# Turning the second of four pieces instead of the last, in a routed mixture kernel on one core

## The chip, the cores and the metric

The kernel runs on one core of a Trainium2 chip. The metric is the device time of one execution in microseconds (us). Before the change the median of three runs is 585.45 us (584.56 to 586.2).

## What is computed

x holds 64 images of 128 channels by 2048 columns, in float32. Each image b has an index into 16 matrices of 128 by 128. The output adds three terms:

```
y      = einsum('bct,bcd->bdt', x, weights[condition])   # per image, (64, 128, 2048)
flat   = y.reshape(8192, 2048)                           # a token is a row (b, d) of 2048 values
scores = softmax(flat @ router_weight.T + router_bias)   # 64 experts
w8     = the 8 largest scores of a token, the rest 0
out    = x + flat * sum(w8) + w8 @ expert_bias           # expert_bias is (64, 2048)
```

## The kernel before, in words

Two images form a pair; there are 32 pairs. Everything large is done in products of float32 values split into a high and a low part (fp32r), so each tile is cast once to its high part (by ScalarE) and subtracted once to get its low part (by VectorE or GpSimd).

The router product is reordered: since the logits are (x^T W) times the router, the kernel first forms z = x times router for a pair, and then multiplies z with the image's matrix. For that x has to be turned, columns into partitions. The 2048 columns of an image are four pieces of 512. A **slot** v = 0 to 7 of a step handles piece n = v // 2 of image r = v % 2 of the pair.

A **step** i works on three pairs at a time, in software pipelining; `steps` (L188) writes out the prologue (steps 0 to 3), a loop of 7 rounds of 4 steps, and two closing steps:

- `new`, pair i: turn x and route it. `transposes` (L279, TensorE) turns a tile of 128 by 512 by four matmuls with the identity into one of four PSUM banks `xt_ps`; `xt_high` (L404, ScalarE) casts it, `xt_low` (L498, VectorE) subtracts; `route` (L297, TensorE) multiplies both parts with the router into `zt_ps`, one piece of both images at a time. The route of the last piece is done in slot 0 of the next step.
- `mid`, pair i-1: the logits and the eight experts. `zt_copy` (ScalarE, slot 1), `turn_z` (TensorE, slot 1), `z_sum` (L516, VectorE, slot 2), `score` (L323, TensorE, slot 3, waits for z_sum), `add_bias` and `top` (VectorE, slot 3), `exponentials` (ScalarE, slot 4), `keep` (L542, VectorE, slot 5), `norm` (ScalarE, slot 6), `turn_kept` (L333, TensorE, slot 7), `kept_high` (ScalarE) and `kept_low` (L553, VectorE) in slot 7. Also `x_high` (L415, ScalarE) and `x_low` (L642, GpSimd) split x for the projection.
- `old`, pair i-2: `project` (L342, TensorE), five matmuls a slot into one of two banks `p_ps`, the fourth with kept_t_hi and the fifth with kept_t_lo; `finish` (L559, VectorE) combines p_ps and x into the output, and SP stores halves of it. Projection v waits until slot v-2 is finished (L348), since there are two banks.

One of the four pieces is not turned by TensorE. SP loads it a second time in another layout (`load_turned`, L227, four DMAs of 128 KB a pair), in which groups of 32 partitions hold 32 channels and the columns of a run of 128. A transpose of VectorE in blocks of 32 by 32 (`relay`, L504) then gives the turned tile in the PSUM bank. Before, this is the last piece, n = 3, slots 6 and 7; `relay` for slot v + 2 is the last thing that VectorE does in slots v = 4 and 5 (L614). The columns of that piece come out in another order within the piece, and the router's columns are taken in the same order at the start (L366 to L372).

The order of work on each engine is that of its `step` function, written by hand, and the engines meet in semaphores. VectorE's order in a slot is: xt_low, kept_low (7), z_sum (2), add_bias (3), keep (5), finish, top (3), relay. TensorE's is: transposes, score (3), turn_kept (7), project, turn_z (1), route. All DMAs are in SP's queue: in the loop, for pair i, the load of its image 0, its turned piece, two half stores of an image of pair i-3, the load of its image 1, and two half stores of the other image (L263 to L269).

Of the kernel before, what the change touches and what calls it, by code (L numbers as in the profile page):

```python
# [40 lines left out]
P = 128  # L41
PIECE = 512
LOWEST = -3.0e38
XRING = 8
UNROLL = 4
RELAID = 1


def adaln_router(nc, x, condition, weights, router_weight, router_bias, expert_bias, out):
    B, C, T = x.shape  # L50
    S, _, D = weights.shape
    E = router_weight.shape[0]
    PIECES = T // PIECE
# [2 lines left out]
    TB = T // P  # L56
    HALF = T // 2
    PH = PIECES // 2
    PLAIN = PIECES - RELAID
    RUN = RELAID * P  # L60
    GROUPS = C // 32
    LOOPS = B // 2 // UNROLL - 1
    assert C == P and D == P and E == 64 and B % (2 * UNROLL) == 0 and PIECES == 4
# [1 line left out]
    with ExitStack() as ctx:  # L65
# [142 lines left out]
        @block.sync  # L208
        def _(sp):
            def load(m, o, r):  # L210
                b = 8 * m + 2 * o + r

                wait(sp, finished, PIECES * (b - XRING + 1))
                place = (2 * o + r) % XRING
                sp.dma_start(x_sb[:, place, :], x[b, :, :]).then_inc(x_loaded[place], 16)  # L215

            def store(m, o, r):
                b = 8 * m + 2 * o + r
                for h in range(2):

                    sp.wait_ge(finished, PIECES * b + PH * (h + 1))
                    sp.dma_start(out[b, :, h * HALF:(h + 1) * HALF],
                                 out_sb[:, r, h * HALF:(h + 1) * HALF]).then_inc(out_stored[r], 16)

            x_pairs = x.rearrange("(i r) (g c) t -> i c (r g) t", r=2, c=32)

            def load_turned(m, o):  # L227
                i = 4 * m + o
                wait(sp, relaid_in_ps, 2 * RELAID * (i - 1))
                for a in range(GROUPS):  # L230
                    t0 = PLAIN * PIECE + a * RUN
                    sp.dma_start(x_turn[32 * a:32 * (a + 1), o % 2, :, :, :].rearrange("p r g s -> p (r g) s"),
                                 x_pairs[i, :, :, t0:t0 + RUN]).then_inc(x_turn_loaded[o % 2], 16)

            sp.dma_start(router_sb, router_weight).then_inc(router_loaded, 16)

            for h, landed in ((0, first_half_loaded), (1, x_loaded)):
                if h == 1:
                    load_turned(0, 0)
                for r in range(2):  # L240
                    cols = slice(h * HALF, (h + 1) * HALF)
                    sp.dma_start(x_sb[:, r, cols], x[r, :, cols]).then_inc(landed[r], 16)
            sp.dma_start(cond_sb[:, :], condition).then_inc(cond_loaded, 16)
            sp.dma_start(w_all, weights.rearrange("s c d -> c s d")).then_inc(w_loaded, 16)
            load(0, 1, 0)
            load(0, 1, 1)
            load_turned(0, 1)
            sp.dma_start(bias_sb[:, :], router_bias.to_broadcast([P, E])).then_inc(bias_loaded, 16)
            for r in range(2):
                sp.dma_start(expert_sb[r * E:(r + 1) * E, :], expert_bias).then_inc(expert_loaded, 16)  # L250
            load(0, 2, 0)
            load(0, 2, 1)
            load_turned(0, 2)
            sp.wait_ge(router_in_ps, 1)

            for r in range(2):
                load(0, 3, r)
                if r == 0:  # L260
                    load_turned(0, 3)
                store(0, 0, r)
            with sp.Fori(0, LOOPS) as m:  # L263
                for i in range(UNROLL, 2 * UNROLL):
                    for r in range(2):
                        load(m, i, r)
                        if r == 0:
                            load_turned(m, i)
                        store(m, i - 3, r)  # L269
            for o in range(1, UNROLL):  # L270
                for r in range(2):
                    store(LOOPS, o, r)
            for s in out_stored:
                sp.wait_ge(s, 16 * B)
# [3 lines left out]
        def _(pe):  # L278
            def transposes(m, o, v):  # L279


                r, n = v % 2, v // 2
                if n >= PLAIN:
                    return
                if first(m, o) and n == 0:
                    pe.wait_ge(first_half_loaded[r], 16)
                if n == (PH if first(m, o) else 0):
                    pe.wait_ge(x_loaded[(2 * o + r) % XRING], loads(m, o, r))

                wait(pe, xt_lo_ready, SLOTS * (4 * m + o) + v - 3)  # L290
                for q in range(BLOCKS):
                    c0 = n * PIECE + q * P
                    last = pe.transpose(xt_ps[v % 4][:, q * P:(q + 1) * P],  # L293
                                        x_sb[:, (2 * o + r) % XRING, c0:c0 + P], ident[:, :])
                last.then_inc(xt_in_ps, 1)
# [69 lines left out]
            pe.wait_ge(router_loaded, 16)  # L365
            for t in range(TB):  # L366
                q = t % (TB // 2)
                if t < PLAIN * BLOCKS:
                    block_of_router = router_sb[:, t * P:(t + 1) * P]
                else:  # L370
                    j = t - PLAIN * BLOCKS
                    block_of_router = router_sb[:, PLAIN * PIECE:T].rearrange("e (k j) -> e j k", k=P)[:, j, :]  # L372
                last = pe.transpose(p_ps[t // (TB // 2)][:, q * E:(q + 1) * E], block_of_router, ident[0:E, 0:E])
            last.then_inc(router_in_ps, 1)

# [27 lines left out]
        def _(act):  # L403
            def xt_high(m, o, v):  # L404
                r, n = v % 2, v // 2
                i = 4 * m + o
                if n < PLAIN:
                    act.wait_ge(xt_in_ps, 2 * PLAIN * i + v + 1)
                else:
                    act.wait_ge(relaid_in_ps, 2 * RELAID * i + v - 2 * PLAIN + 1)  # L410
                wait(act, routed, PIECES * i + n - 1)
                act.copy(xt_hi[:, n % 2, :, r, :],  # L412
                         xt_ps[v % 4][:, :].rearrange("p (q c) -> p q c", c=P)).then_inc(xt_hi_ready, 1)
# [83 lines left out]
        def _(dve):  # L497
# [5 lines left out]

            def relay(m, o, v):  # L504

                r, k = v % 2, v // 2 - PLAIN
                i = 4 * m + o
                if v == 2 * PLAIN:
                    dve.wait_ge(x_turn_loaded[o % 2], 16 * GROUPS * (2 * m + o // 2 + 1))
                wait(dve, xt_lo_ready, SLOTS * i + v - 3)  # L510
                dve.transpose(xt_ps[v % 4][:, :].rearrange("p (q g c) -> p q g c", g=GROUPS, c=32),  # L511
                              x_turn[:, o % 2, r, :, :].rearrange("p g (c q) -> p q g c", c=32)[
                                  :, k * BLOCKS:(k + 1) * BLOCKS, :, :]
                              ).then_inc(relaid_in_ps, 1)

            def z_sum(m, o):  # L516
# [63 lines left out]
            def step(m, j, new, mid, old):  # L580
                i = UNROLL + j
                for v in range(SLOTS):

                    if i == 1 and v == 0:
                        dve.wait_ge(w_all_hi_ready, 1)
                        dve.tensor_tensor(w_all_hl[:, 1, :, :], w_all, w_all_hl[:, 0, :, :].bitcast(F32),
                                          ALU.subtract).then_inc(w_all_ready, 1)
                    if i == 1 and v == 5:
                        dve.wait_ge(expert_hi_ready, 1)
                        dve.tensor_tensor(expert_hl[E:2 * E, :], expert_sb[E:2 * E, :],  # L590
                                          expert_hl[E:2 * E, :].bitcast(F32),
                                          ALU.subtract).then_inc(expert_ready, 1)
                    if new:
                        xt_low(m, i, v)
                    if mid and v == 7:
                        kept_low(m, i - 1)
                    if mid and v == 2:
                        z_sum(m, i - 1)
                    if mid and v == 3:
                        if i == 1:  # L600
                            dve.wait_ge(bias_loaded, 16)
                        add_bias(m, i - 1)

                        dve.wait_ge(logits_ready, 4 * m + i)
                    if mid and v == 5:
                        keep(m, i - 1)
                    if old:
                        if i == 2 and v == 0:
                            dve.wait_ge(w_all_ready, 1)
                            dve.wait_ge(expert_ready, 1)  # L610
                        finish(m, i - 2, v)
                    if mid and v == 3:
                        top(m, i - 1)
                    if new and 2 * PLAIN <= v + 2 < SLOTS:  # L614
                        relay(m, i, v + 2)

            steps(dve, step)
# [68 lines left out]
```

## Time and profile before

| what | value |
|---|---|
| median of the runs | 585.45 us |
| the profiled execution | 586.3 us, its span 584.4 us |
| TensorE (PE) busy | 552.6 us, 95% of the span |
| VectorE (DVE) busy | 478.1 us, 82% |
| ScalarE (ACT) busy | 365.1 us, 62% |
| GpSimd (POOL) busy | 381.3 us, 65% |
| TensorE's granted clock | 0.988 in the mean; 1.00 from 130 us to the end |
| DMA queue | 153.67 MB, 80.8% of the 16 engines' span |

The page of the profile is one execution seen by the hardware profiler. Busy times of TensorE overlap from one matmul to the next, so its 95% says that it is rarely empty and not that it works at its peak. In the timelines each row is one instruction or a merged run of them (x4): start, duration, engine, line, operation, output and inputs, count, and in brackets the idle time ahead of it. PEld is the load of weights into TensorE, which runs beside its matmuls.

### The profile page before, as it was taken

Reading aid. Unit: us, or ns where it says so; the run is one execution under the profiler, and the core shown is the slowest. Engines: PE = TensorE matmul, PEld = TensorE weight load, DVE = VectorE, ACT = ScalarE, POOL = GpSimd, SP = SyncE. Lnnn points to the kernel's source line nnn. Section 1 sums busy time; section 2 is a strip of 40 time slices with the busy share of each in tenths; the row PEclk is TensorE's granted clock in tenths of the full one; section 3 lists DMA queues with packets and bytes.
Section 4 is the critical chain, followed back from the end, with each engine's and each line's share of the span. In section 5 each row is a group of like instructions: output and inputs, shape, how many; then the busy total and the mean of one; then the engine's idle time right before and its main releaser. Section 6 shows DMA issues by size and latency. Waiting matters only on the chain.

```text
span 584.4 us, 12814 instructions
## 1 busy us (share of the span) xinstructions
PE 552.6 (95%) x3344; PEld 474.0 (81%) x3344; DVE 478.1 (82%) x1060; ACT 365.1 (62%) x773; POOL 381.3 (65%) x391
## 2 busy tenths in 40 slices
PE   5629999999999999999999999999999999999997
PEld 4528778888888888888888888888888888888865
DVE  3767898888888888888888888888888888888874
ACT  3465566766667676666767666676766667676652
POOL 0245757666776766677676667767666776766676
PEclk9959999999999999999999999999999999999999
DMA  8983778898888889888888988888898888889235
GB/s 253 305 271 122 228 250 271 285 322 255 282 257 282 265 279 318 259 264 267 279 273 278 311 270 270 257 282 266 282 307 253 280 270 272 275 282 310 120 146 214
DMA packets 63682, 153.86 MB, mean 263 GB/s; under 512 B 5362, under 2 KB 38130, under 8 KB 55538
## 3 DMA queue, kind: packets, MB, share of 16 engines
q1 hardware_dynamic: 63666, 153.67, 80.8%
q8 instruction: 7, 0.11, 0.1%
q14 instruction: 9, 0.07, 0.0%
HBM read 86.54 MB, written 67.11 MB: 263 GB/s over the span
## 4 chain that ended last, share of the span: by engine, by line
PE 89%; DVE 4%; SPq 3%; DMA 2%; issue 1%; ACT 1%; ACTq 0%; DVEq 0%
PE zt_ps L306 19%; PE xt_ps L293 13%; PE p_ps L354 12%; PE p_ps L359 11%; PE p_ps L356 10%; PE p_ps L355 10%; PE p_ps L360 10%; PE scores_ps L329 2%; DMA out_sb<-L_ffn_expert_bias 2%; PE scores_ps L338 1%; SPq L215 1%; PE scores_ps L320 1%; DVE out_sb L568 1%; DVE e_kept L547 1%; DVE xt_ps L511 1%
## 5 line engine op out<-in xcount | busy, mean ns | idle before, releaser
L649 POOL TENSOR_TENSOR x_lo<-x_sb,x_hi 128x512 fp32r<-128x512 f32 x256 | 327.1, 1302 | 156.4 <-ACT x_hi L420 155.7
L501 DVE TENSOR_TENSOR xt_lo<-xt_ps,xt_hi 128x512 fp32r<-128x512 f32 x256 | 173.7, 679 | 78.6 <-ACT xt_hi L412 78.5
L412 ACT CAST xt_hi<-xt_ps 128x512 fp32r<-128x512 f32 x256 | 149.7, 585 | 139.2 <-PE xt_ps L293 136.6
L568 DVE SCALAR_TENSOR_TENSOR out_sb<-p_ps,w_sum,x_sb 128x512 f32<-128x512 f32 x256 | 188.4, 736 | 11.4 <-PE p_ps L360 9.7
L420 ACT CAST x_hi<-x_sb 128x1024 fp32r<-128x1024 f32 x128 | 134.0, 1048 | 0.2 <-PE p_ps L360 0.2
L306 PE MATMUL zt_ps<-xt_hi,router_hl 128*128 128x256 f32 x512 | 129.0, 284 | 0.7 <-DVE xt_lo L501 0.7
L306 PE MATMUL zt_ps<-xt_lo,router_hl 128*128 128x256 f32 x512 | 128.7, 284 | 0.0
L354 PE MATMUL p_ps<-x_hi,w_hl 128*128 128x512 f32 x256 | 119.7, 468 | 2.6 <-issue 0.5
L293 PE MATMUL xt_ps<-ident,x_sb 128*128 128x128 f32 x768 | 116.5, 276 | 4.0 <-DMA x_sb<-x 4.0
L359 PE MATMUL p_ps<-expert_hl,kept_t_hi 128*128 128x512 f32 x256 | 104.1, 407 | 0.0
L306 PEld LDWEIGHTS zt_ps<-xt_hi,router_hl 128*128 128x128 f32 x512 | 97.7, 191 | 6.8 <-DVE xt_lo L501 1.2
L293 PEld LDWEIGHTS xt_ps<-ident,x_sb 128*128 128x128 f32 x768 | 92.3, 142 | 12.5 <-DMA x_sb<-x 4.6
L306 PEld LDWEIGHTS zt_ps<-xt_lo,router_hl 128*128 128x128 f32 x512 | 98.0, 191 | 5.0
L356 PE MATMUL p_ps<-x_hi,w_hl 128*128 128x512 f32 x256 | 101.1, 395 | 0.0
L355 PE MATMUL p_ps<-x_lo,w_hl 128*128 128x512 f32 x256 | 100.8, 394 | 0.0
L360 PE MATMUL p_ps<-expert_hl,kept_t_lo 128*128 128x512 f32 x256 | 100.4, 392 | 0.0
L511 DVE STREAM_TRANSPOSE xt_ps<-x_turn 128x512 f32<-128x512 f32 x64 | 71.8, 1122 | 0.0
L359 PEld LDWEIGHTS p_ps<-expert_hl,kept_t_hi 128*128 128x128 f32 x256 | 48.2, 188 | 20.0 <-DVE kept_t_lo L555 10.2
L354 PEld LDWEIGHTS p_ps<-x_hi,w_hl 128*128 128x128 f32 x256 | 48.6, 190 | 13.2 <-issue 10.6
L356 PEld LDWEIGHTS p_ps<-x_hi,w_hl 128*128 128x128 f32 x256 | 48.2, 188 | 11.1
L360 PEld LDWEIGHTS p_ps<-expert_hl,kept_t_lo 128*128 128x128 f32 x256 | 48.3, 189 | 9.9
L355 PEld LDWEIGHTS p_ps<-x_lo,w_hl 128*128 128x128 f32 x256 | 49.0, 192 | 1.3
(41 smaller groups left out, 357.4 us busy)
## 6 DMA issues: line engine op xcount, KB each, us to landing
out<-out_sb SPq DMA_DIRECT2D x128, 512.0 KB, 3.8
x_sb<-x SPq DMA_DIRECT2D x62, 1024.0 KB, 6.5
x_turn<-x SPq DMA_DIRECT2D x128, 128.0 KB, 6.1
x_sb<-x SPq DMA_DIRECT2D x4, 512.0 KB, 7.4
out_sb<-L_ffn_expert_bias SPq DMA_DIRECT2D x2, 512.0 KB, 9.2
x_sb<-L_ffn_router_weight SPq DMA_DIRECT2D x1, 512.0 KB, 5.5
bias_sb<-L_ffn_router_bias SPq DMA_DIRECT2D x1, 32.0 KB, 9.4
cond_sb<-itok_B SPq DMA_DIRECT2D x1, 0.2 KB
```

The lines of the kernel that those rows point to most:

```text
L293: last = pe.transpose(xt_ps[v % 4][:, q * P:(q + 1) * P], x_sb[:, (2 * o + r) % XRING, c0:c0 + P], ident[:, :])
L306: last = pe.matmul(zt_ps[:, 0:2 * P], router_hl[:, t, :, :].rearrange("p a e -> p (a e)"), xt[:, n % 2, q, :, :].rearrange("p r c -> p (r ...
L354: pe.matmul(acc, w[:, 0, :], x_hi[:, r, cols], start=True, stop=False)
L355: pe.matmul(acc, w[:, 0, :], x_lo[:, r, cols], start=False, stop=False)
L356: pe.matmul(acc, w[:, 1, :], x_hi[:, r, cols], start=False, stop=False)
L359: pe.matmul(acc, kept_t_hi[:, o % 2, r, :], expert_hl[:, cols], start=False, stop=False)
L360: pe.matmul(acc, kept_t_lo[:, o % 2, r, :], expert_hl[:, cols], start=False, stop=True).then_inc(p_ready, 1)
L412: act.copy(xt_hi[:, n % 2, :, r, :], xt_ps[v % 4][:, :].rearrange("p (q c) -> p q c", c=P)).then_inc(xt_hi_ready, 1)
L420: act.copy(x_hi[:, r, cols], x_sb[:, (2 * o + r) % XRING, cols]).then_inc(x_hi_ready, 1)
L501: dve.tensor_tensor(xt_lo[:, n % 2, :, r, :], xt_ps[v % 4][:, :].rearrange("p (q c) -> p q c", c=P), xt_hi[:, n % 2, :, r, :].bitcast(F32) ...
L568: dve.scalar_tensor_tensor(out_sb[:, r, cols], p_ps[n % 2][:, :], w_sum[:, o % 2, r:r + 1], x_sb[:, (2 * o + r) % XRING, cols], ALU.mult, ...
L649: pool.tensor_tensor(x_lo[:, r, cols], x_sb[:, (2 * o + r) % XRING, cols], x_hi[:, r, cols].bitcast(F32), ALU.subtract).then_inc(x_lo_read ...
```

## The change

The turned piece becomes the second, n = 1 (TURNED = 1), slots 2 and 3. SP loads columns 512 to 1023 in the second layout instead of columns 1536 to 2047. TensorE transposes in slots 0, 1, 4, 5, 6 and 7; VectorE calls `relay` for slots 2 and 3 at the end of slots 0 and 1. The counts in the semaphore waits and the router's columns follow. RELAID, a number of pieces that was 1, is gone.

```diff
-RELAID = 1
+TURNED = 1
...
-    PLAIN = PIECES - RELAID
-    RUN = RELAID * P
+    PLAIN = PIECES - 1
+    RUN = P
...
             def load_turned(m, o):
                 i = 4 * m + o
-                wait(sp, relaid_in_ps, 2 * RELAID * (i - 1))
+                wait(sp, relaid_in_ps, 2 * (i - 1))
                 for a in range(GROUPS):
-                    t0 = PLAIN * PIECE + a * RUN
+                    t0 = TURNED * PIECE + a * RUN
...
             for h, landed in ((0, first_half_loaded), (1, x_loaded)):
-                if h == 1:
-                    load_turned(0, 0)
                 for r in range(2):
                     cols = slice(h * HALF, (h + 1) * HALF)
                     sp.dma_start(x_sb[:, r, cols], x[r, :, cols]).then_inc(landed[r], 16)
+                if h == 0:
+                    load_turned(0, 0)
...
             def transposes(m, o, v):
...
-                if n >= PLAIN:
+                if n == TURNED:
                     return
...
-                if t < PLAIN * BLOCKS:
+                if t // BLOCKS == TURNED:
+                    block_of_router = router_sb[:, TURNED * PIECE:(TURNED + 1) * PIECE].rearrange(
+                        "e (k j) -> e j k", k=P)[:, t % BLOCKS, :]
+                else:
                     block_of_router = router_sb[:, t * P:(t + 1) * P]
...
             def xt_high(m, o, v):
...
-                if n < PLAIN:
-                    act.wait_ge(xt_in_ps, 2 * PLAIN * i + v + 1)
+                if n == TURNED:
+                    act.wait_ge(relaid_in_ps, 2 * i + v - 2 * TURNED + 1)
                 else:
-                    act.wait_ge(relaid_in_ps, 2 * RELAID * i + v - 2 * PLAIN + 1)
+                    act.wait_ge(xt_in_ps, 2 * PLAIN * i + (v if n < TURNED else v - 2) + 1)
...
             def relay(m, o, v):
 
-                r, k = v % 2, v // 2 - PLAIN
+                r = v % 2
                 i = 4 * m + o
-                if v == 2 * PLAIN:
+                if v == 2 * TURNED:
                     dve.wait_ge(x_turn_loaded[o % 2], 16 * GROUPS * (2 * m + o // 2 + 1))
                 wait(dve, xt_lo_ready, SLOTS * i + v - 3)
...
-                    if new and 2 * PLAIN <= v + 2 < SLOTS:
+                    if new and (v + 2) // 2 == TURNED:
                         relay(m, i, v + 2)
```

## Rows read from the trace of the kernel before

**Rows 1.** The page's chain that ended last: share of the span by engine.

```profile
PE 89%; DVE 4%; SPq 3%; DMA 2%; issue 1%; ACT 1%; ACTq 0%; DVEq 0%
```

**Rows 2.** Waits: engine, line, whom it waited for; us, times, longest.

```profile
PEld p_ps L354 <- issue: 10.6, 35, 0.5
PEld p_ps L359 <- DVE kept_t_lo L555: 10.2, 31, 0.4
```

**Rows 3.** Timeline of TensorE, one steady step: start us, us, engine, line, operation.

```profile
301.61 0.60 PE L293 MATMUL xt_ps<-ident,x_sb 128*128 128x128 f32 x4
302.26 0.49 PE L354 MATMUL p_ps<-x_hi,w_hl 128*128 128x512 f32 x1
...
303.69 0.28 PE L306 MATMUL zt_ps<-xt_hi,router_hl 128*128 128x256 f32 x1
...
304.64 0.60 PE L293 MATMUL xt_ps<-ident,x_sb 128*128 128x128 f32 x4
305.00 0.48 PE L354 MATMUL p_ps<-x_hi,w_hl 128*128 128x512 f32 x1
...
306.24 0.38 PE L320 MATMUL scores_ps<-ident,zt_sb 128*128 128x128 f32 x2
...
317.29 0.38 PE L338 MATMUL scores_ps<-ident,kept_twice 128*128 128x128 f32 x2
317.43 0.48 PE L354 MATMUL p_ps<-x_hi,w_hl 128*128 128x512 f32 x1
```

**Rows 4.** Timeline of VectorE, the same step and the next.

```profile
301.41 0.72 DVE L568 SCALAR_TENSOR_TENSOR out_sb<-p_ps,w_sum,x_sb 128x512 f32<-128x512 f32 x1
...
302.66 0.40 DVE L555 TENSOR_TENSOR kept_t_lo<-scores_ps,kept_t_hi 128x256 fp32r<-128x256 f32 x1
...
305.90 0.69 DVE L501 TENSOR_TENSOR xt_lo<-xt_ps,xt_hi 128x512 fp32r<-128x512 f32 x1 [0.93 <-ACT xt_hi L412]
306.50 0.74 DVE L568 SCALAR_TENSOR_TENSOR out_sb<-p_ps,w_sum,x_sb 128x512 f32<-128x512 f32 x1
...
308.32 0.41 DVE L519 TENSOR_REDUCE z_sb<-scores_ps 128x128 f32<-128x256 f32 x1
...
316.15 0.75 DVE L568 SCALAR_TENSOR_TENSOR out_sb<-p_ps,w_sum,x_sb 128x512 f32<-128x512 f32 x1
316.82 1.14 DVE L511 STREAM_TRANSPOSE xt_ps<-x_turn 128x512 f32<-128x512 f32 x1
317.87 0.66 DVE L501 TENSOR_TENSOR xt_lo<-xt_ps,xt_hi 128x512 fp32r<-128x512 f32 x1
```

**Rows 5.** Timeline of VectorE: z_sum of steps 2, 4 and 31.

```profile
49.99 0.41 DVE L519 TENSOR_REDUCE z_sb<-scores_ps 128x128 f32<-128x256 f32 x1
...
86.61 0.41 DVE L519 TENSOR_REDUCE z_sb<-scores_ps 128x128 f32<-128x256 f32 x1
...
547.14 0.41 DVE L519 TENSOR_REDUCE z_sb<-scores_ps 128x128 f32<-128x256 f32 x1
```

**Rows 6.** Timeline of VectorE: keep's second instruction, steps 3 and 17.

```profile
76.03 1.30 DVE L547 SCALAR_TENSOR_TENSOR e_kept<-e_all,e_rest 128x64 f32<-128x64 f32 x1
...
315.78 0.22 DVE L547 SCALAR_TENSOR_TENSOR e_kept<-e_all,e_rest 128x64 f32<-128x64 f32 x1
```

**Rows 7.** Timeline of GpSimd: x_lo beside them.

```profile
75.84 2.63 POOL L649 TENSOR_TENSOR x_lo<-x_sb,x_hi 128x512 fp32r<-128x512 f32 x2 [2.60 <-ACT x_hi L420]
...
315.85 7.69 POOL L649 TENSOR_TENSOR x_lo<-x_sb,x_hi 128x512 fp32r<-128x512 f32 x6 [2.36 <-ACT x_hi L420]
```

**Rows 8.** Timeline of VectorE in the drain: z_sum.

```profile
562.56 0.41 DVE L519 TENSOR_REDUCE z_sb<-scores_ps 128x128 f32<-128x256 f32 x1
```

**Rows 9.** Timeline of TensorE in the drain: score.

```profile
563.12 0.63 PE L329 MATMUL scores_ps<-z_sb,w_sb 128*128 128x64 f32 x4
```

**Rows 10.** Timeline of ScalarE: xt_high of slot 5.

```profile
314.24 0.59 ACT L412 CAST xt_hi<-xt_ps 128x512 fp32r<-128x512 f32 x1 [0.39 <-PE xt_ps L293]
```

**Rows 11.** The page's DMA issues: count, KB each, us to landing.

```profile
x_turn<-x SPq DMA_DIRECT2D x128, 128.0 KB, 6.1
```

More of the change, by code:

```diff
@@ L367, in _ @@
                 q = t % (TB // 2)
-                if t < PLAIN * BLOCKS:
+                if t // BLOCKS == TURNED:
+                    block_of_router = router_sb[:, TURNED * PIECE:(TURNED + 1) * PIECE].rearrange(
+                        "e (k j) -> e j k", k=P)[:, t % BLOCKS, :]
+                else:
                     block_of_router = router_sb[:, t * P:(t + 1) * P]
-                else:
-                    j = t - PLAIN * BLOCKS
-                    block_of_router = router_sb[:, PLAIN * PIECE:T].rearrange("e (k j) -> e j k", k=P)[:, j, :]
                 last = pe.transpose(p_ps[t // (TB // 2)][:, q * E:(q + 1) * E], block_of_router, ident[0:E, 0:E])
@@ L511, in relay @@
                 dve.transpose(xt_ps[v % 4][:, :].rearrange("p (q g c) -> p q g c", g=GROUPS, c=32),
-                              x_turn[:, o % 2, r, :, :].rearrange("p g (c q) -> p q g c", c=32)[
-                                  :, k * BLOCKS:(k + 1) * BLOCKS, :, :]
+                              x_turn[:, o % 2, r, :, :].rearrange("p g (c q) -> p q g c", c=32)
                               ).then_inc(relaid_in_ps, 1)
```

## The prediction, made before the changed kernel was seen

> **What bounds the kernel now.** I read the views from coarse to fine. The chain of waits comes first: TensorE holds 89% of the chain that ended last [rows 1]. So only time in which TensorE stands moves the end. The table of waits says where it stands: 35 times ahead of the first matmul of a projection (10.6 us) and 31 times ahead of the matmul with kept_t_hi (10.2 us), both of them once a step [rows 2]. Then the start of one step in TensorE's timeline, from the transposes of slot 0 at 301.61 [rows 3]. Transposes cost 0.36 us when a projection follows (304.64 to 305.00) and a projection 1.24 (305.00 to 306.24). In slot 0 the transposes take 0.65 (301.61 to 302.26) and the projection 1.43 (302.26 to 303.69), so TensorE loses 0.29 + 0.19 = 0.48 us there. A step takes 17.06 us (from the z_sum at 86.61 to that at 547.14 it is 27 steps, 460.53 us [rows 5]), so without waits it would take about 16.6. VectorE's timeline names the causes [rows 4]. The first projection needs slot 6 of the step before finished: that starts at 301.41 and lasts 0.72, and the matmul starts 0.13 later. The matmul with kept_t_hi needs kept_low, which starts at 302.66 and lasts 0.40. Both are late because VectorE is behind at the end of a step: it turns two tiles in slots 4 and 5, each for 1.05 us (316.82 to 317.87 in the next step).
>
> Last, the spacing of the 30 full steps (2 to 31, with all three kinds of work). From 49.99 to 86.61 there are two steps in 36.62 us, 2.5 more than 2 x 17.06 [rows 5]. In them the second instruction of keep took 1.30 us (at 76.03) where it takes 0.22 later, and GpSimd's x_lo had started 0.19 before it, at 75.84 [rows 6, 7].
>
> **The change, part by part.** TensorE does the same matmuls. Two groups of four transposes leave slots 2 and 3 and come into slots 6 and 7, so the 16.6 us stay. ScalarE's casts are the same. The DMAs have the same count and size and stand at the same places in SP's queue: the start issues first halves, turned piece, second halves, as before. VectorE's two turns move from the end of slots 4 and 5 to the end of slots 0 and 1. In front of each in the queue is the finish of its slot; behind the second stand xt_low of slot 2 and then z_sum, for which TensorE's score waits in slot 3.
>
> *What goes.* Take the start of slot 0's transposes in the next step as 0. TensorE starts the transposes of slot 7 about 1.8 before (0.4, turn_kept 0.14, projection 1.24 [rows 3]), so xt_low of slot 7 starts at -0.55 (1.26 behind its transposes, as 304.64 to 305.90 shows [rows 3, 4]), kept_low 0.60 later at about 0, and is ready at 0.45; the weight load of kept_t_hi wants it at about 0.9. The transposes of slot 6 start 2.55 before those of slot 7, the projection 0.36 later at -4.0, finish 1.50 behind it (305.00 to 306.50) at -2.5; it is wanted at 0.36. So both waits of slot 0 go: 30 x 0.47 = -14.1 us. Bounds: 0 (if VectorE stays late) and -14.4.
>
> *What comes.* I time everything from T1, the start of slot 1's transposes.
> VectorE: xt_low of slot 1 starts at T1 + 1.26, finish 0.60 later (305.90 to 306.50), the turn 0.67 later (316.15 to 316.82), xt_low of slot 2 1.05 later, z_sum 0.60 later: T1 + 4.18 [rows 4]. In the drain z_sum starts at 562.56 and score at 563.12, 0.56 later, and score waits for it there [rows 8, 9]. So score can start at T1 + 4.74.
> TensorE: transposes 0.36, projection 1.24, turn_z 0.14 (as turn_kept, 317.29 to 317.43), projection 1.24, route 0.95 (303.69 to 304.64), and then score, with no transposes ahead of it any more: T1 + 3.93 [rows 3].
> So score waits 0.81 us, say 0.80, in each of 30 steps: +24.0 us. Before, z_sum started at 308.32, T1 + 3.68, and TensorE had two more groups of transposes ahead of score, so it did not wait. The first turn (slot 0) doesn't add to it: from the start of the step xt_low starts at about 1.3, finish at 1.9, the turn at 2.6 and ends at 3.65, and xt_low of slot 1 cannot start before 2.55 + 1.26 = 3.8. That margin is only 0.15. Bounds of the wait: 0.5 if each of the five spacings is 0.06 too long, 1.1 if each is as much too short; I take the sum, since every term is a row.
> Behind score nothing new binds: add_bias, finish and top come later in the step, but slots 4 and 5 have no turns now, so VectorE is idle again ahead of xt_low of slot 5.
>
> *The contended keep.* keep's instructions read two SBUF operands. In steps 1 to 3 x_lo starts before the second of them. In the steady step it is the other way round by a hair: 315.78 against 315.85 [rows 6, 7]. Now xt_low of slot 5 no longer waits for a turn: it starts 0.62 behind the start of ScalarE's xt_high (0.62 is 1.26 less the 0.64 from transposes to cast; here 314.24 [rows 10]), and the second e_kept 0.73 later, at xt_high + 1.35, against x_lo at xt_high + 1.61. So the block goes in steps 2 and 3: -2.5 us. In step 1 one turn stands ahead of keep, and behind keep comes turn_kept, which ends the prologue; the turn is gone from there, and all behind it comes 1.0 us earlier. Bounds of the two together: 0 and -4.7 (a block of 1.2 in step 1 gone too).
> The Trainium skill (SBUF — State Buffer, "Who interferes with whom") says that a VectorE instruction with two SBUF inputs contends with a GpSimd instruction that reads SBUF, and that whichever issues first keeps the other out for the whole instruction. The trace agrees: the 1.30 us at 76.03 end with the first x_lo. By that rule a flipped order of the two would be a cost in every step, which is the second rival.
>
> *Waits on the data.* The turned piece is needed four slots earlier. It lands 6.1 us after its issue in the median [rows 11], and SP issues it early in the step before its own, so by that some 8 us of the 17 are left. In the prologue a turn may wait for it, beside the load of the expert weights, for which all stand there: cost 0, up to +2 if that cover is thinner than it looks.
>
> **Sum.** +24.0 - 14.1 - 2.5 - 1.0 = +6.4 us. The profiled execution has a span of 584.4 and took 586.3, so it would be 592.7; it lies 0.85 above the median of the runs, 585.45. On the median: 591.9 us.
>
> **Rivals.**
> 1. *Faster: z_sum is in time.* If the wait of score is s, the time is 591.9 - 30 x (0.80 - s): it is no change at s = 0.59, 576.9 at s = 0.3, and 567.9 at s = 0. For it: both waits of slot 0 do go, and VectorE has idle time in slot 1 (0.93 us ahead of xt_low [rows 4]) and the next two. Against it: that idle time can't be used, since the turn of slot 1 stands between an xt_low that can't be earlier and z_sum, and TensorE reaches score two groups of transposes earlier than before.
> 2. *Slower still: keep is blocked in every step.* Place: keep in slot 5, if x_lo starts before it. Price: keep ends 1.1 us later, kept_low too, and the wait ahead of kept_t_hi comes back at about 0.4 a step (12 us), and the 2.5 us are not won: 606 us. It decides from a keep that is 0.26 us later than I have it.
> 3. *The turned piece is late in each step.* It would stop xt_low of slot 1, and every 0.1 us late is 3 us. Against it: the 8 us of cover, and no wait of a turn for a DMA in the table of waits; a tenth of a step late, 1.7 us, would be 643 us.
> 4. *No change that can be measured*, by an s near 0.59, where gain and loss cancel: 585.4.
>
> **Chances.** Forecast 0.76, rival 1 0.14, rivals 2 and 3 together 0.03, rival 4 0.07. The predicted time is the forecast's, 591.9; its own range is 588.9 to 594.9 (0.1 us a step). To leave out no more than 2 in 10 I reach to 585.5, over most of rival 4, and to 596. Within 0.3% (1.8 us) is about what a measurement of this kernel can't tell from no change. Faster 0.14, same 0.07, slower 0.79.
>
> **What would show it.** In the changed profile: a step of 17.4 us; a wait of TensorE on VectorE's z_sum ahead of score, some 30 times, about 0.8 each and the largest of TensorE's; the waits ahead of the first projection and of kept_t_hi gone; no e_kept of 1.3 us from step 2 on; VectorE idle ahead of xt_low in slots 4 and 5. If score does not wait, or a step is under 17.2, I am wrong in "what comes"; if the waits of slot 0 are still there, in "what goes". A long e_kept in later steps is rival 2, a turn that waits for a DMA in the loop rival 3.

## The result, and the profile after

The changed kernel took 594.01 us in the median of four runs (592.05 to 594.1), against 585.78 for the kernel before (584.56 to 586.2, four runs). That is 8.2 us slower; 6.4 us slower, 591.9 us, was forecast. The ratio, estimated from all the runs and not from the two medians, is 1.0134, with a 95% interval of 1.0114 to 1.0154. The profiled execution is the shortest of the four, 592.05 us with a span of 590.1, against 584.4 before. In a second set, five runs gave 592.62 us against 586.76 (eight runs), 5.9 us slower and 1.0102 times as long (1.0070 to 1.0133).

The page after: busy times of the engines, and the chain that ended last by engine. The chain answers to [rows 1].

```profile
PE 548.3 (93%) x3344; PEld 478.1 (81%) x3344; DVE 478.2 (81%) x1060; ACT 367.6 (62%) x773; POOL 379.5 (64%) x391
...
PE 73%; DVE 14%; issue 5%; ACT 4%; DMA 1%; SPq 1%; POOL 0%; POOLq 0%; DVEq 0%; ACTq 0%
```

TensorE held 89% of the chain before and 73% now. VectorE has 14%, with nearly the same busy time as before (478.2 us, 478.1 before): it does the same work, but TensorE waits for it.

The table of waits after, to be read against [rows 2]: engine, line, whom it waited for; us in total, times, longest.

```profile
PE scores_ps L329 <- DVE z_sb L518: 17.7, 30, 0.6
...
PEld p_ps L354 <- issue: 1.8, 6, 0.5
...
PEld p_ps L359 <- DVE kept_t_lo L554: 0.2, 1, 0.2
```

The two waits of slot 0 have fallen from 10.6 and 10.2 us to 1.8 and 0.2. In their place there is one that the kernel before did not have: score on z_sum, 30 times, one in each full step.

One step in TensorE's timeline, to be read against [rows 3]: the transposes and the first projection of slot 0, the transposes of slot 1, score and the projection behind it, and the transposes of the next step.

```profile
303.07 0.60 PE L293 MATMUL xt_ps<-ident,x_sb 128*128 128x128 f32 x4
303.43 0.48 PE L354 MATMUL p_ps<-x_hi,w_hl 128*128 128x512 f32 x1
...
305.62 0.60 PE L293 MATMUL xt_ps<-ident,x_sb 128*128 128x128 f32 x4
...
310.29 0.63 PE L329 MATMUL scores_ps<-z_sb,w_sb 128*128 128x64 f32 x4 [0.59 <-DVE z_sb L518]
310.73 0.48 PE L354 MATMUL p_ps<-x_hi,w_hl 128*128 128x512 f32 x1
...
320.48 0.60 PE L293 MATMUL xt_ps<-ident,x_sb 128*128 128x128 f32 x4
```

And in VectorE's: xt_low and finish of slot 1, the second turn, xt_low of slot 2, z_sum; finish of slot 6 and kept_low at the end; the next z_sum. It answers to [rows 4, 5].

```profile
306.88 0.69 DVE L501 TENSOR_TENSOR xt_lo<-xt_ps,xt_hi 128x512 fp32r<-128x512 f32 x1
307.48 0.74 DVE L567 SCALAR_TENSOR_TENSOR out_sb<-p_ps,w_sum,x_sb 128x512 f32<-128x512 f32 x1
308.14 1.10 DVE L511 STREAM_TRANSPOSE xt_ps<-x_turn 128x512 f32<-128x512 f32 x1
309.15 0.67 DVE L501 TENSOR_TENSOR xt_lo<-xt_ps,xt_hi 128x512 fp32r<-128x512 f32 x1
309.74 0.40 DVE L518 TENSOR_REDUCE z_sb<-scores_ps 128x128 f32<-128x256 f32 x1
...
318.16 0.74 DVE L567 SCALAR_TENSOR_TENSOR out_sb<-p_ps,w_sum,x_sb 128x512 f32<-128x512 f32 x1
...
320.53 0.41 DVE L554 TENSOR_TENSOR kept_t_lo<-scores_ps,kept_t_hi 128x256 fp32r<-128x256 f32 x1
...
327.15 0.40 DVE L518 TENSOR_REDUCE z_sb<-scores_ps 128x128 f32<-128x256 f32 x1
```

The step is 17.41 us long (303.07 to 320.48, and 309.74 to 327.15), where it was 17.06. From T1 = 305.62 VectorE needs 1.26 + 0.60 + 0.66 + 1.01 + 0.59 = 4.12 us to z_sum, and score starts 0.55 behind it, at T1 + 4.67. In slot 0 the first projection follows its transposes after 0.36 us, as elsewhere. No step is longer: from the z_sum of step 2, at 48.65, to that of step 31, at 553.41, there are 504.76 us in 29 intervals of 17.41 (497.15 us before, in uneven ones).

The spans differ by 5.75 us: 7.61 more between those two z_sum, 1.34 less ahead of them, 0.52 less behind.

### The profile page after: what moved, and what is told of

It is laid out like the page before. It is cut to its first block, busy times and chain, and to the rows that moved or that the text cites. A ratio compares the mean times of both kernels' runs of the same rounds, so it can differ in the third digit from the quotient of the medians.

```text
span 590.1 us, 12813 instructions
## 1 busy us (share of the span) xinstructions
PE 548.3 (93%) x3344; PEld 478.1 (81%) x3344; DVE 478.2 (81%) x1060; ACT 367.6 (62%) x773; POOL 379.5 (64%) x391
## 4 chain that ended last, share of the span: by engine, by line
PE 73%; DVE 14%; issue 5%; ACT 4%; DMA 1%; SPq 1%; POOL 0%; POOLq 0%; DVEq 0%; ACTq 0%
PE zt_ps L306 16%; PE xt_ps L293 14%; PE p_ps L354 8%; PE p_ps L356 8%; PE p_ps L359 8%; PE p_ps L360 8%; PE p_ps L355 8%; DVE xt_lo L501 5%; DVE xt_ps L511 4%; PE scores_ps L329 3%; ACT xt_hi L412 3%; DVE out_sb L567 3%; DVE z_sb L518 2%; PE scores_ps L338 1%; DMA x_turn<-x 1%
## 5 line engine op out<-in xcount | busy, mean ns | idle before, releaser
L306 PE MATMUL zt_ps<-xt_hi,router_hl 128*128 128x256 f32 x512 | 130.7, 287 | 4.6 <-DVE xt_lo L501 4.6
L306 PE MATMUL zt_ps<-xt_lo,router_hl 128*128 128x256 f32 x512 | 130.3, 286 | 0.0
L293 PEld LDWEIGHTS xt_ps<-ident,x_sb 128*128 128x128 f32 x768 | 94.1, 143 | 12.3
L306 PEld LDWEIGHTS zt_ps<-xt_lo,router_hl 128*128 128x128 f32 x512 | 99.2, 194 | 4.9
L359 PE MATMUL p_ps<-expert_hl,kept_t_hi 128*128 128x512 f32 x256 | 101.2, 395 | 0.0
```

What stands on the lines that cost most here:

```text
L293: last = pe.transpose(xt_ps[v % 4][:, q * P:(q + 1) * P], x_sb[:, (2 * o + r) % XRING, c0:c0 + P], ident[:, :])
L306: last = pe.matmul(zt_ps[:, 0:2 * P], router_hl[:, t, :, :].rearrange("p a e -> p (a e)"), xt[:, n % 2, q, :, :].rearrange("p r c -> p (r ...
L359: pe.matmul(acc, kept_t_hi[:, o % 2, r, :], expert_hl[:, cols], start=False, stop=False)
```

## Experiments

The theory: a step is set by the path from slot 1's transposes over xt_low, finish, the turn and xt_low of slot 2 to z_sum, in VectorE's queue, and on to score. The main rival: VectorE has too much to do in the first half of a step, in whatever order, or TensorE's new order costs something by itself. A second matter was keep, which GpSimd's x_lo can keep out.

**More runs of the changed kernel.** No edit.

> The changed kernel as it is, for more runs and a second profile. Its first profiled execution (592.05 us, mean granted clock 0.993) was 2 us under its three other runs (clock 0.988). Theory: the steps are the same 17.41 us in all of them and the 2 us lie in the prologue, where TensorE runs at half clock for longer. Then a profile near 594 us shows the same spacing of z_sum and a lower clock only ahead of 60 us. Rival: the slower runs have longer steps (0.07 us each); then the spacing is 17.47.

592.62 us, all five runs between 591.85 and 593.01, with clocks from 0.988 to 0.991. The profiled run has steps of 17.41 us again and a span of 590.6 us. The profiled run of this set did not show a 594, so what the three slower runs of the first set had is not in any trace. The clock alone isn't enough for it: the three had a mean clock of 0.988 and spans of 592.0 to 592.1, and two runs of this set had the same clock and spans of 590.9 and 591.0. The clock does bear on the comparison with the kernel before, whose eight runs of this set lie between 0.979 and 0.988: the two of them at 0.988 took 585.32 and 584.93 us, the two of the changed kernel at 0.988 took 593.01 and 592.91. Between these the difference is 7.8 us.

**z_sum ahead of the turn.**

```diff
-                    if mid and v == 2:
-                        z_sum(m, i - 1)
...
+                    if mid and v == 1:
+                        z_sum(m, i - 1)
                     if new and (v + 2) // 2 == TURNED:
                         relay(m, i, v + 2)
```

> The changed kernel, with z_sum moved in VectorE's queue from behind xt_low of slot 2 to ahead of the second turn (end of slot 1). Nothing else moves. Theory (place in the queue): z_sum starts 1.6 us earlier, score no longer waits, a step falls from 17.41 to about 16.66, and the time to 594 - 30 x 0.75 = 571.5 us, less than the kernel before. Rival (VectorE carries too much in the first half of a step, whatever the order): the second turn is 0.33 us later, and the wait goes to route or to the next projection; a step stays above 17.2 and the time above 588.

567.0 us in the median of four runs (566.41 to 567.46), 0.9665 times the kernel before (0.9627 to 0.9702). VectorE's timeline, one step: finish of slot 1, z_sum, the second turn, xt_low of slot 2; then keep's second instruction.

```profile
310.83 0.74 DVE L567 SCALAR_TENSOR_TENSOR out_sb<-p_ps,w_sum,x_sb 128x512 f32<-128x512 f32 x1
311.49 0.41 DVE L518 TENSOR_REDUCE z_sb<-scores_ps 128x128 f32<-128x256 f32 x1
311.82 1.13 DVE L511 STREAM_TRANSPOSE xt_ps<-x_turn 128x512 f32<-128x512 f32 x1
312.86 0.67 DVE L501 TENSOR_TENSOR xt_lo<-xt_ps,xt_hi 128x512 fp32r<-128x512 f32 x1
...
319.05 0.22 DVE L546 SCALAR_TENSOR_TENSOR e_kept<-e_all,e_rest 128x64 f32<-128x64 f32 x1
```

TensorE's: the transposes of slot 1, and score.

```profile
308.97 0.60 PE L293 MATMUL xt_ps<-ident,x_sb 128*128 128x128 f32 x4
...
312.89 0.56 PE L329 MATMUL scores_ps<-z_sb,w_sb 128*128 128x64 f32 x4
```

Score starts 3.92 us behind the transposes of slot 1, without waiting, and the turn behind z_sum costs nothing. A step takes 16.58 us. So the price of z_sum's place is 17.41 - 16.58 = 0.83 us a step: 0.75 until score starts, and 0.07 because TensorE starts up again more slowly (the projection behind score starts 0.44 after it instead of 0.37). The place of one instruction decides between 6 us slower and 20 us faster than before (both in this set). The rival falls: VectorE does all the same work in that half of the step, and TensorE has the same new order. The time was 4.5 us under what I expected. Of that, 2.4 us are the step without waits, which is 16.58 and not 16.66, and 1.4 the start from 594, where the changed kernel took 592.62 in this set.

**Half as far.** z_sum as the first instruction of slot 2, behind the turn but ahead of xt_low.

```diff
+                    if mid and v == 2:
+                        z_sum(m, i - 1)
                     if new:
                         xt_low(m, i, v)
...
-                    if mid and v == 2:
-                        z_sum(m, i - 1)
```

> The changed kernel, with z_sum moved half as far as in e1_zsum_before_turn: it is the first of VectorE's instructions of slot 2, ahead of xt_low but behind the second turn. Theory: z_sum starts 0.6 us earlier than in the changed kernel, and of the 0.83 us that a step gained there (17.41 to 16.58) about 0.6 come back: 16.8 us a step, about 574 us. Rival (it was the turn's distance to the casts that mattered in e1_zsum_before_turn, not z_sum's place): 17.41 a step and 592.

573.62 us in one run. Two z_sum of VectorE and the first one's score:

```profile
299.84 0.39 DVE L518 TENSOR_REDUCE z_sb<-scores_ps 128x128 f32<-128x256 f32 x1
...
316.65 0.38 DVE L518 TENSOR_REDUCE z_sb<-scores_ps 128x128 f32<-128x256 f32 x1
```

```profile
300.38 0.63 PE L329 MATMUL scores_ps<-z_sb,w_sb 128*128 128x64 f32 x4
```

A step of 16.81 us (16.80 in the mean of steps 4 to 31): 0.60 us less than 17.41, which is about the distance from xt_low to z_sum (0.59). Score still waits, 0.54 behind z_sum.

**More work ahead of z_sum.** A small reduction, with a result that nothing reads, at the end of slot 1.

```diff
+                    if mid and v == 1:
+                        dve.tensor_reduce(spare[:, :], ident[:, :], AX.X, ALU.add)
                     if new and (v + 2) // 2 == TURNED:
                         relay(m, i, v + 2)
```

> The changed kernel, with one more small VectorE instruction (a reduction of 128 by 128, result unused) at the end of slot 1, ahead of the second turn. Theory: VectorE's chain from xt_low of slot 1 to z_sum sets the step, so its whole cost, about 0.2 us, is added to each of 30 steps: 17.6 us a step, 600 us. Rival (score waits for something else, or the chain has slack): the step stays at 17.41 and the time at 592 to 594.

599.61 us in one run. VectorE's timeline, the added instruction, the turn and z_sum:

```profile
312.28 0.28 DVE L615 TENSOR_REDUCE spare<-ident 128x1 f32<-128x128 f32 x1
312.47 1.12 DVE L512 STREAM_TRANSPOSE xt_ps<-x_turn 128x512 f32<-128x512 f32 x1
...
314.09 0.40 DVE L519 TENSOR_REDUCE z_sb<-scores_ps 128x128 f32<-128x256 f32 x1
```

The turn starts 0.19 behind it, and a step takes 17.62 us, 0.21 more. What is put ahead of z_sum is paid in full.

**The same work at the end of the step.** The reduction with `v == 6`, once in the changed kernel and once in the kernel before.

> The changed kernel, with the same small VectorE reduction as in e3_more_ahead_of_zsum (it took 0.21 us a step there), but at the end of slot 6. Theory (the waits of slot 0 are gone because VectorE has slack at the end of a step now, about 0.4 us ahead of kept_low's use): nothing changes, 17.41 us a step, about 592.5 us. Rival (the end of a step is as tight as before): 17.6 us a step, 599.

592.78 us in one run. Two z_sum of VectorE:

```profile
310.45 0.40 DVE L519 TENSOR_REDUCE z_sb<-scores_ps 128x128 f32<-128x256 f32 x1
...
327.86 0.40 DVE L519 TENSOR_REDUCE z_sb<-scores_ps 128x128 f32<-128x256 f32 x1
```

17.41 us a step: the added work costs nothing.

> The kernel before, with the same reduction at the end of slot 6. Theory: before, VectorE's queue sets the wait ahead of kept_t_hi at the end of a step, so the 0.21 us are felt in each step: 17.27 us a step instead of 17.06, 591.5 us. Rival (the wait ahead of kept_t_hi comes from ScalarE's kept_high or has slack): 17.06 and 585 to 587.

592.6 us in one run; from step 4 on steps of 17.21 to 17.27 us, 17.23 in the mean, instead of 17.06. The waits of slot 0 in this run (its lines are one further down than those of [rows 2]):

```profile
PEld p_ps L360 <- DVE kept_t_lo L556: 15.8, 31, 0.6
...
PEld p_ps L355 <- issue: 10.7, 35, 0.5
```

The wait ahead of kept_t_hi has grown from 10.2 to 15.8 us, and the one ahead of the first projection is as it was, since slot 6 is finished before the added instruction. 5.6 us over 31 steps is 0.18 a step. So VectorE's queue did set the end of a step before, and has slack there after the change. The run is 6.5 us above the kernel before: 27 steps that are 0.17 longer make 4.7 us, and the two early steps, in which keep is kept out, took 18.50 and 19.58 us instead of 18.32 and 18.31, which makes 1.5.

**The third piece instead of the second.** TURNED = 2, and the wait for the first pair's second halves moved to the transposes that now need it.

```diff
-TURNED = 1
+TURNED = 2
...
-                if n == (PH if first(m, o) else 0):
+                if n == (PH + 1 if first(m, o) else 0):
```

> The changed kernel with the third piece turned by VectorE (slots 4 and 5, the turns at the end of slots 2 and 3, behind z_sum). Theory (place in the queue): z_sum has no turn ahead of it, so score doesn't wait, and the end of the step has no turn either, so slot 0 doesn't wait: a step near 16.7. But xt_low of slot 5 is now about 0.5 us behind its cast, so keep's second instruction should start behind GpSimd's x_lo and be kept out for about 1 us in every step, which turn_kept may feel with up to 0.3: 571 to 580 us, 574 as one value. Rival (any turn ahead of slot 4 costs): 588 or more.

638.74 us (638.66 to 638.8), 1.0885 times the kernel before (1.0843 to 1.0926), far off what I expected. VectorE's timeline: keep's two instructions, and z_sum; GpSimd's x_lo; TensorE's turn_kept.

```profile
301.30 1.28 DVE L546 SCALAR_TENSOR_TENSOR e_kept<-e_all,e_rest 128x64 f32<-128x64 f32 x1
...
302.51 1.31 DVE L546 SCALAR_TENSOR_TENSOR e_kept<-e_all,e_rest 128x64 f32<-128x64 f32 x1
...
312.94 0.41 DVE L518 TENSOR_REDUCE z_sb<-scores_ps 128x128 f32<-128x256 f32 x1
```

```profile
301.20 2.54 POOL L648 TENSOR_TENSOR x_lo<-x_sb,x_hi 128x512 fp32r<-128x512 f32 x2 [2.13 <-ACT x_hi L420]
```

```profile
304.88 0.44 PE L338 MATMUL scores_ps<-ident,kept_twice 128*128 128x128 f32 x2 [1.19 <-ACT kept_twice L454]
```

Both instructions of keep take 1.3 us each, as long as one x_lo: the first waits out the first x_lo, GpSimd starts the next, and the second instruction waits that out too. The step is 18.97 us long, and turn_kept waits 1.19. Two parts of the theory held: score does not wait (it starts 1.12 behind z_sum, as before), and keep is kept out. The time did not: 574 us and faster than before was expected, and it came out slower, where the rival had put it. For keep I had 1 us, and the two instructions take 2.2 us more than their 0.2 each.

**The third piece, with keep ahead of xt_low in slot 5.**

```diff
+                    if mid and v == 5:
+                        keep(m, i - 1)
                     if new:
                         xt_low(m, i, v)
...
-                    if mid and v == 5:
-                        keep(m, i - 1)
```

> The kernel of e2_third_piece with keep moved ahead of xt_low in slot 5. There a step took 18.97 us, and both instructions of keep took 1.3 us where GpSimd's x_lo ran. Theory (two operands in SBUF are kept out by x_lo, and that alone made e2_third_piece slow): keep starts 0.3 us ahead of x_lo, both take 0.2, and with no other wait a step takes 16.6 to 16.7: 567 to 571 us. Rival (the turns in slots 2 and 3 make add_bias, top and the exponentials late, whoever is ahead): a step stays above 18 and the time above 610.

587.4 us (586.64 to 588.21), 1.0028 times the kernel before (1.0015 to 1.0040). VectorE's z_sum, finish of slot 4 and keep's second instruction; TensorE's projection of slot 6:

```profile
306.57 0.41 DVE L518 TENSOR_REDUCE z_sb<-scores_ps 128x128 f32<-128x256 f32 x1
...
312.71 0.72 DVE L567 SCALAR_TENSOR_TENSOR out_sb<-p_ps,w_sum,x_sb 128x512 f32<-128x512 f32 x1
...
313.49 0.22 DVE L546 SCALAR_TENSOR_TENSOR e_kept<-e_all,e_rest 128x64 f32<-128x64 f32 x1
```

```profile
313.58 0.47 PE L354 MATMUL p_ps<-x_hi,w_hl 128*128 128x512 f32 x1 [0.43 <-DVE out_sb L567]
```

keep takes 0.22 again, and 51 of the 52 us that e2_third_piece had lost against the kernel before come back. So the cause of that loss was the order of keep and x_lo, and the rival, a step above 18, does not hold. The theory's "no other wait" does not hold either: the projection of slot 6 waits for slot 4 to be finished (312.71 + 0.72), which stands behind the turn of slot 3, and a step is 17.24 instead of 16.6. It waits in e2_third_piece too (12.8 us in 30 waits in both runs). So a turn in slot 3 has a price of its own, and the rival of e2_third_piece was right in that.

**The kernel before, with keep ahead of xt_low in slot 5.** The same edit.

> The kernel before with keep moved ahead of xt_low in slot 5, nothing else. Theory: this takes away the blocked keep in steps 2 and 3 (and a part of it in step 1) and leaves the steady step with its waits in slot 0 as it is: all steps 17.06 us, 2.5 to 3.5 us less than before, 582 to 583.5. Rival (the long first two steps have another cause, such as the transfers of the prologue): they stay at 18.3 and the time as before.

583.98 us (583.45 to 584.89, nine runs), 0.9967 times the kernel before (0.9953 to 0.9981). The z_sum of steps 2 and 4, to be read against [rows 5]:

```profile
49.35 0.41 DVE L519 TENSOR_REDUCE z_sb<-scores_ps 128x128 f32<-128x256 f32 x1
...
83.86 0.41 DVE L519 TENSOR_REDUCE z_sb<-scores_ps 128x128 f32<-128x256 f32 x1
```

34.51 us for two steps instead of 36.62: 2.1 us less, which is what the time fell by. The long first steps were mostly a kept out keep. They are still 17.23 and 17.28 us long and not 17.06, and the time is just above the 582 to 583.5 that I expected.

**keep behind finish in slot 5**, in the changed kernel.

```diff
-                    if mid and v == 5:
-                        keep(m, i - 1)
...
                     if mid and v == 3:
                         top(m, i - 1)
+                    if mid and v == 5:
+                        keep(m, i - 1)
```

> The changed kernel with keep moved behind finish in slot 5, 0.66 us later than now, so that it starts behind GpSimd's x_lo in each step. This is the second rival of the prediction, made on purpose. Theory (whichever starts first keeps the other out): both instructions of keep take 1.3 us as in e2_third_piece, keep ends some 2.9 us later, turn_kept waits for 1.5 to 2 of them: 19 to 19.4 us a step, 638 to 652 us. What the prediction gave as the price of that rival: 606. If nothing is kept out, 0.66 us late is within the slack: 17.41 and 592.

648.49 us in one run. VectorE's z_sum and keep's two instructions; GpSimd's x_lo:

```profile
300.13 0.40 DVE L518 TENSOR_REDUCE z_sb<-scores_ps 128x128 f32<-128x256 f32 x1
...
307.43 1.10 DVE L546 SCALAR_TENSOR_TENSOR e_kept<-e_all,e_rest 128x64 f32<-128x64 f32 x1
...
308.46 1.31 DVE L546 SCALAR_TENSOR_TENSOR e_kept<-e_all,e_rest 128x64 f32<-128x64 f32 x1
```

```profile
307.16 2.53 POOL L648 TENSOR_TENSOR x_lo<-x_sb,x_hi 128x512 fp32r<-128x512 f32 x2 [3.37 <-ACT x_hi L420]
```

Both are kept out again; a step takes 19.19 us. In the changed kernel the input of turn_kept is ready 1.09 us before turn_kept starts, so 0.66 us of lateness would fit in; by way of x_lo it costs 1.8 us a step.

## Why the forecast came out, step by step

- *The waits of slot 0 go.* Right. kept_low starts 0.05 behind the next step's transposes (320.53 against 320.48; "at about 0" was forecast), finish of slot 6 2.3 ahead of them (2.5 forecast). e4_more_at_the_end shows the slack, and e5_before_more_at_the_end that there was none before. Size: the step without waits is 16.58 us, so the waits had cost 0.48 a step before the change (0.47 taken).
- *Score waits for z_sum.* Right in place, in the order of the queue and in size: 0.83 us a step against 0.80. The parts were z_sum at T1 + 4.12 (4.18 forecast), score 0.55 behind it (0.56), TensorE ready at T1 + 3.92 (3.93), and 0.07 of slower start that I had left out. The two small misses cancel. The idle time that the page gives for score, 17.7 us or 0.59 a time, is less than what is lost: what this wait costs is read from the spacing of the matmuls around it.
- *The blocked keep goes in steps 2 and 3.* Right: keep's second instruction starts 0.24 us ahead of x_lo in the steady step (316.52 against 316.76; 0.26 forecast), and there is no e_kept of 1.3 us from step 2 on; of the later ones the row at 72.84 stands here for all (VectorE, step 3; 1.30 us in [rows 6]):

```profile
72.84 0.22 DVE L546 SCALAR_TENSOR_TENSOR e_kept<-e_all,e_rest 128x64 f32<-128x64 f32 x1
```

- *The prologue 1.0 us earlier.* Mis-sized. VectorE, the reciprocal that ends keep in step 1, and z_sum of step 2:

```profile
38.50 0.18 DVE L550 RECIPROCAL inv_sums<-sums 128x4 f32<-128x4 f32 x1
...
48.65 0.40 DVE L518 TENSOR_REDUCE z_sb<-scores_ps 128x128 f32<-128x256 f32 x1
```

The reciprocal was at 38.89 before, so only 0.4 us came of the turn that left, since ScalarE's cast of slot 4 in step 1 now waits for its transposes (it starts at 32.40 instead of 31.79). keep of step 1 was kept out as before. z_sum of step 2 is still 1.3 us earlier than in [rows 5]: TensorE's granted clock was back at 1.00 (2.4 GHz) 0.6 us into step 2, at 42.3 us, and before only at 45.8, so that the transposes of slot 1 start 2.9 us behind those of slot 0 there, against 4.3 before. From 25 to 50 us the granted clock was 0.86 in the mean, 0.73 before. How much of this is the change is open: in e0_after_again it was 0.80 and that z_sum came at 49.12, in e4_more_at_the_end 0.73 and 49.36. At the same mean clock as before 0.6 of the 1.3 us are left; the other 0.7 differ from one execution of this prologue to the next.
- *The sum.* With the measured sizes, the steps alone make 24.9 - 14.4 - 2.5 = +8.0 us, 0.6 more than the forecast's 7.4. The profiled execution is only 5.7 longer in its span (592.7 us was forecast and 592.05 measured), since the prologue and the end took off 2.3 and not 1.0, a part of it by an early return of the clock. So that this number came out so near is partly luck. On the medians it is 594.01 against 591.9, and 8.2 us in the first set and 5.9 in the second lie on both sides of the 6.4 of the sum; between the runs of equal mean clock of the second set it was 7.8. What the other three runs of the first set had in addition, some 2 us, stays open.
- *Rival 1* did not come about, and was priced rightly: with a wait of 0 its formula gives 567.9 us, and e1_zsum_before_turn took 567.0.
- *Rival 2* did not come about, and its price was wrong: 606 us forecast, 648.5 measured where it was made to happen. The step that failed is "keep ends 1.1 us later": it was counted for one instruction, and both are kept out, one x_lo each. And the only wait that was priced was the one ahead of kept_t_hi, at 0.4 a step; TensorE waits ahead of turn_kept as well, and longer. From the waits of e9_keep_last:

```profile
PE scores_ps L338 <- ACT kept_twice L454: 39.8, 32, 3.8
...
PEld p_ps L359 <- DVE kept_t_lo L554: 17.0, 31, 1.0
```

The Trainium skill (SBUF — State Buffer, "Who interferes with whom") says that the loser of such a pair blocks fully; e2_third_piece shows it twice in a row, 1.28 and 1.31 us.
- *Rival 3* (turned data late) did not come about: the one wait of a turn for a DMA in the table is 0.3 us.
- Of the signs that I named, two were off. The wait ahead of score shows as 0.59 us a time and not 0.8. And VectorE is idle ahead of xt_low in slot 5 (0.75 us), but not in slot 4, since top now ends just there.

## What to carry to other kernels

Work that is moved within a step to where an engine is idle can still make the kernel slower: not the idle time of that stretch decides, but what stands behind the new place in the engine's queue, and who waits for it. Walk from the moved instruction to the first one that another engine needs, with the durations of the trace, and see whether that one could stand ahead of it; here it could, and that was worth 26 us (567.0 against 592.62). keep, whose VectorE instructions read two operands in SBUF, has to start ahead of GpSimd's x_lo; behind it, its two instructions cost two blocks.

## What the runs showed of the hardware that I had not expected

When GpSimd had several x_lo in a row (1.27 us each), VectorE got one of keep's instructions in between two of them: e_kept took 1.28 and then 1.31 us in e2_third_piece, and 1.10 and 1.31 in e9_keep_last. A lateness of keep of a few tenths of a us thus made keep 2.0 to 2.2 us longer, and a step 1.7 us (18.97 against 17.24, e2_third_piece and e6_third_piece_keep_first) or 1.8 us longer.

Whether x_lo keeps an instruction out could turn on less than these times resolve. The first e_kept of step 3 started 0.06 us behind x_lo both in the kernel before and in e5_before_more_at_the_end; it took 0.19 us in the one and 1.31 in the other, where the step became 19.58 us.

When score waited, the next matmul came 0.44 us behind it, in all the kernels here in which it did; when it did not wait, 0.37.
